# Layer 1's projection from float32r halves, with its weights loaded in the LoRA stage and every loop unrolled

### What does this kernel compute?

```python
x = x + _layernorm(_L0_attn_ref(_layernorm(x), L0_attn_Wq, L0_attn_Wk, L0_attn_Wv, L0_attn_Wo))
x = x + _layernorm(_L0_ffn_ref(_layernorm(x), W, b, A, Bm, Wr))
x = x + _layernorm(_L1_attn_ref(_layernorm(x), wq, wk, wv, wo))
x = x + _layernorm(_L1_ffn_ref(_layernorm(x), ...))

def _L1_attn_ref(x, wq, wk, wv, wo):
    q, k, v = (proj(wq), proj(wk), proj(wv))
    q, k = _apply_rope(q, sin, cos), _apply_rope(k, sin, cos)
    scores = jnp.einsum('bnth,bnsh->bnts', q, k) * (1.0 / math.sqrt(h))
    attn = jax.nn.softmax(jnp.where(causal, scores, -jnp.inf), axis=-1)
    return jnp.einsum('btc,dc->btd', einsum('bnts,bnsh->bnth', attn, v), wo)
```

### What does the change do?

Layer 1's projection is a new function. It keeps a high and a low float32r half of the transposed rows, of the value weights, and of each weight tile (a ring of three, made again in each chunk), and sums three float32r products in place of each float32 one. ScalarE makes the high halves, of the rotated queries and keys too, VectorE the low ones. Layer 1's weights are loaded during the LoRA stage, one stack of layer 1 is loaded in the projection in place of three, the others at attention's start, and the hardware loops over chunks are unrolled.

```diff
-def project(k, layer, w, kv_heads, scratch, units, stacks, next_w=None):
+def project(k, layer, w, kv_heads, scratch, units, stacks):
...
                 load_weights(k, sp, 0, w, w["late"], w["late_loaded"])
-                load_weights(k, sp, 1, next_w, FRONT, next_w["front_loaded"])
-                load_weights(k, sp, 1, next_w, next_w["late"], next_w["late_loaded"])
-            with sp.Fori(0, HALVES) as c:
+            for c in range(0, HALVES):
                 sends(sp, c)
...
+
+
+PART_RING = 3
...
+def project_halves(k, layer, w, kv_heads, scratch, units, stacks):
...
+        xh, xl = sb("x_high", [P, KT, CH], F32R), sb("x_low", [P, KT, CH], F32R)
+        if wide:
+            vh, vl = sb("v_high", [P, KT, CH], F32R), sb("v_low", [P, KT, CH], F32R)
...
+        wh = [sb(f"w_high{i}", [P, KT, P], F32R) for i in range(PART_RING)]
+        wl = [sb(f"w_low{i}", [P, KT, P], F32R) for i in range(PART_RING)]
...
+        turn_bank, qk_bank, v_bank = k.bank[0:2], k.bank[2:5], k.bank[5:7]
+        VALUES_BEHIND = [((t + 1) * QK) // TPC - 1 for t in range(TPC)]
...
+            ahead = (step for u in range(stacks["early"]) for step in stack_loads(sp, stacks, scratch, kv_heads, u, u))
+            each = -(-stacks["early"] * 4 * SLOTS // (2 * QK))
...
+            for n in range(N):
+                i = n % PART_RING
+                if n in (1, 3):
+                    pool_row_statistics(k, pool, s, (n // 2 + 2,))
+                pool.wait_ge(products, 2 * n + 2)
+                pool.tensor_tensor(straight[i][:, :], straight[i][:, :], swapped[i][:, :], ALU.add).then_inc(rotated, 1)
+                if n < QK:
+                    pool.wait_ge(rotated, n + 1)
+                    for j in range(n * 2 * stacks["early"] // QK, (n + 1) * 2 * stacks["early"] // QK):
+                        set_key_ones(pool, stacks, j)
+                        pool.wait_ge(stacks["rows_set"], j + 1)
...
+            def weight_high(n):
+
+                if n >= PART_RING:
+                    act.wait_ge(proj_ready, n - PART_RING + 1)
+                nc.scalar.activation(wh[n % PART_RING][:, :, :], weight(n % QK), ACT.Copy).then_inc(wh_ready, 1)
...
+            def part_high(n):
+
+                i = n % PART_RING
+                act.wait_ge(rotated, n + 1)
+                if n >= PART_RING:
+                    act.wait_ge(parts_sent[i], sent(n))
+                nc.scalar.activation(parts[i][:, 0, :], straight[i][:, :], ACT.Copy).then_inc(high_ready, 1)
...
+            def high_columns(c, t):
+
+                n = c * TPC + t
+                act.wait_ge(turned, n + 1)
+                if c > 0:
+                    act.wait_ge(proj_ready, c * QK)
+                    act.wait_ge(v_ready, n - TPC + 1)
...
+                nc.scalar.activation(xh[:, :, at], bank, ACT.Copy).then_inc(high_copied, 1)
...
+            for n in range(N):
+                c, m = divmod(n, QK)
+                if n + PART_RING < N:
+                    weight_high(n + PART_RING)
+                if n > 0:
+                    part_high(n - 1)
...
+                if c + 1 < NCH and m < TPC:
+                    if m == 0:
+                        act.wait_ge(s["rows_ready"], c + 2)
+                    normalize(c + 1, m)
+                if c + 1 < NCH and m == QK - 1:
+                    for t in range(TPC):
+                        high_columns(c + 1, t)
...
+            def turn(c, t):
+
+                n = c * TPC + t
+                pe.wait_ge(made, n + 1)
+                if n >= 2:
+                    pe.wait_ge(low_made if wide else high_copied, n - 1)
...
+            def values(c, t):
...
+                    for kt in range(KT):
+                        for i, (column, value) in enumerate(((xh, vh), (xh, vl), (xl, vh))):
+                            mm = nc.tensor.matmul(v_bank[t % 2][:, :], column[:, kt, t * P:(t + 1) * P], value[:, kt, :],
+                                                  start=(kt == 0 and i == 0), stop=(kt == KT - 1 and i == 2))
...
+            for t in range(TPC):
+                turn(0, t)
+            for n in range(N):
+                c, m = divmod(n, QK)
+                pe.wait_ge(wl_ready, n + 1)
+                if m == 0:
+                    pe.wait_ge(low_made, (c + 1) * TPC)
+                if n >= PART_RING:
+                    pe.wait_ge(proj_used, n - PART_RING + 1)
+                for kt in range(KT):
+                    for i, (weight_, column) in enumerate(((wh, xh), (wh, xl), (wl, xh))):
+                        mm = nc.tensor.matmul(qk_bank[n % PART_RING][:, :], weight_[n % PART_RING][:, kt, :], column[:, kt, :],
+                                              start=(kt == 0 and i == 0), stop=(kt == KT - 1 and i == 2))
+                mm.then_inc(proj_ready, 1)
+                for t in range(TPC - 1):
+                    if VALUES_BEHIND[t] == m:
+                        values(c, t)
+                if c + 1 < NCH and m == QK - 2:
+                    turn(c + 1, 0)
+                    turn(c + 1, 1)
+                if m == QK - 1:
+                    values(c, TPC - 1)
+                    if c + 1 < NCH:
+                        turn(c + 1, 2)
+                        turn(c + 1, 3)
+
...
+            def weight_low(n):
+
+                dve.wait_ge(wh_ready, n + 1)
+                nc.vector.tensor_tensor(wl[n % PART_RING][:, :, :], weight(n % QK), wh[n % PART_RING][:, :, :].bitcast(F32),
+                                        ALU.subtract).then_inc(wl_ready, 1)
...
+            def part_low(n):
+
+                i = n % PART_RING
+                dve.wait_ge(high_ready, n + 1)
+                nc.vector.tensor_tensor(parts[i][:, 1, :], straight[i][:, :], parts[i][:, 0, :].bitcast(F32), ALU.subtract
+                                        ).then_inc(parts_ready, 1)
...
+            def low_columns(c, t):
...
+                dve.wait_ge(high_copied, c * TPC + t + 1)
...
+            for n in range(N):
+                c, m = divmod(n, QK)
+                i = n % PART_RING
+                if n in (1, 3):
+                    dve_row_statistics(k, dve, s, loaded, (n // 2 + 2,))
+                at = slice(c % HALVES * CH, (c % HALVES + 1) * CH)
+                if n >= PART_RING:
+                    dve.wait_ge(parts_ready, n - PART_RING + 1)
+                dve.wait_ge(proj_ready, n + 1)
+                nc.vector.tensor_tensor(straight[i][:, :], qk_bank[i][:, :], cos[:, at], ALU.mult).then_inc(products, 1)
+                nc.vector.stream_shuffle(swapped[i][:, :], qk_bank[i][:, :], [r ^ (HD // 2) for r in range(32)]).then_inc(proj_used, 1)
+                if n + PART_RING < N:
+                    weight_low(n + PART_RING)
+                if n > 0:
+                    part_low(n - 1)
+                dve.wait_ge(proj_used, n + 1)
+                nc.vector.tensor_tensor(swapped[i][:, :], swapped[i][:, :], sin[:, at], ALU.mult).then_inc(products, 1)
+                if c + 1 < NCH and m == QK - 1:
+                    for t in range(TPC):
+                        low_columns(c + 1, t)
+            part_low(N - 1)
...
-                if isinstance(u, int) and u < SETS:
-                    sp.wait_ge(stacks["rows_set"], 2 * SETS)
+                if u < SETS:
+                    sp.wait_ge(stacks["rows_set"], 2 * u + 2)
...
+            for n in range(2 * stacks["early"], 2 * SETS):
+                set_key_ones(pool, stacks, n)
+                pool.wait_ge(stacks["rows_set"], n + 1)
...
-            for n in range(2 * stacks["early"], 2 * SETS):
-                set_key_ones(nc.vector, stacks, n)
...
-                with pool.Fori(1, NCH) as c:
+                for c in range(1, NCH):
...
-def ffn_lora(k, w):
+def ffn_lora(k, w, next_w):
...
+        @block.sync
+        def _(sp):
+            load_weights(k, sp, 1, next_w, FRONT, next_w["front_loaded"])
+            load_weights(k, sp, 1, next_w, next_w["late"], next_w["late_loaded"])
...
-        w1 = place_weights(k, w1_ctx, 1, shapes(HEADS), "right")
...
-                project(k, 0, w0, 8, scratch[0][0:2], units, stacks, w1)
+                project(k, 0, w0, 8, scratch[0][0:2], units, stacks)
...
-            ffn_lora(k, w0)
+            w1 = place_weights(k, w1_ctx, 1, shapes(HEADS), "right")
+            ffn_lora(k, w0, w1)
...
-        stacks = place_stacks(k, stacks_ctx, 1, HEADS, SETS)
-        project(k, 1, w1, HEADS, scratch[1][0:2], units, stacks)
+        stacks = place_stacks(k, stacks_ctx, 1, HEADS, 1)
+        project_halves(k, 1, w1, HEADS, scratch[1][0:2], units, stacks)
```

More of the change, by code:

```diff
@@ L166, in row_statistics, with dve_row_statistics @@
                 rstd_done=sem("rstd_done"), rows_ready=sem("rows_ready"))
-def dve_row_statistics(k, dve, s, loaded=None):
+def dve_row_statistics(k, dve, s, loaded=None, chunks=range(NCH)):
     nc = k.nc
-    for c in range(NCH):
+    for c in chunks:
         tiles = range(c * TPC, (c + 1) * TPC)
@@ L185, in dve_row_statistics, with pool_row_statistics @@
```

(14 more changed lines are left out.)

149 lines of the change are left out of this document (added).

### What did one profiled run look like?

The page is one execution under the profiler, slowest core; times in us unless marked ns, Lnnn a source line. Parts: engine busy times, 40 slices in busy tenths (PEclk is TensorE's granted clock), DMA queues, the critical chain, the costliest instruction groups (busy, mean ns, idle before and its releaser), DMA issues. The chain is left out here.

```text
span 1895.9 us, 35232 instructions
## 1 busy us (share of the span) xinstructions
PE 1760.4 (93%) x13696; PEld 1001.4 (53%) x13696; DVE 1310.1 (69%) x2152; ACT 919.6 (49%) x1154; POOL 478.4 (25%) x851
## 2 busy tenths in 40 slices
PE   6979999999999798899989999999987499999997
PEld 3544454454444454344444444455443278888886
DVE  5678999989943555455588999899919866545454
ACT  3205777777784343211126777777763333434332
POOL 4311222222221211433312222222226552000000
PEclk9977999999999899899959999999999699999999
DMA  8351233322300000225603455444234231000000
GB/s 324 127 126 24 39 49 53 55 44 39 54 4 1 0 1 0 78 89 136 174 2 52 57 70 70 61 57 62 36 96 117 55 78 39 23 1 23 1 23 23
DMA packets 57891, 112.04 MB, mean 59 GB/s; under 512 B 19687, under 2 KB 20727, under 8 KB 57224
## 3 DMA queue, kind: packets, MB, share of 16 engines
q1 hardware_dynamic: 54104, 98.81, 25.6%
q0 software_dynamic: 2048, 9.51, 1.7%
q10 hardware_dynamic: 1584, 1.57, 0.2%
HBM read 77.36 MB, written 32.51 MB: 58 GB/s over the span
## 5 line engine op out<-in xcount | busy, mean ns | idle before, releaser
L831 ACT ACTIVATE att_probs<-banks 128x1024 f32<-128x1024 f32 x576 | 587.5, 1026 | 297.0 <-PE banks L735 296.9
L873 DVE TENSOR_REDUCE att_chunk_max<-banks 128x2 f32<-128x1024 f32 (+2 forms) x640 | 628.7, 1010 | 68.2 <-PE banks L725 30.0
L672 POOL TENSOR_SCALAR_AFFINE_SELECT att_probs<-att_probs 128x256 f32<-128x256 f32 x512 | 199.6, 408 | 676.6 <-ACT att_probs L831 676.6
L758 PE MATMUL banks<-att_probs,att_v_unit 128*17 128x256 f32 (+1 forms) x5120 | 366.4, 368 | 0.9 <-POOL att_probs L672 0.3
L715 PE MATMUL banks<-att_k_stack,att_q_stack 48*128 48x512 f32 (+3 forms) x1536 | 312.8, 418 | 18.1 <-DVE att_chunk_max L873 9.2
L735 PE MATMUL banks<-att_q_stack,att_k_stack 50*128 50x512 f32 (+3 forms) x1536 | 294.6, 421 | 9.0 <-DVE att_chunk_max L873 6.9
L735 PEld LDWEIGHTS banks<-att_q_stack,att_k_stack 50*128 50x128 f32 x1536 | 132.2, 189 | 245.5 <-issue 176.8
L439 PE MATMUL banks<-proj_xT,w_front 128*128 128x512 f32 x416 | 186.8, 602 | 5.8 <-ACT proj_xT L234 5.8
L715 PEld LDWEIGHTS banks<-att_k_stack,att_q_stack 48*128 48x128 f32 x1536 | 155.8, 199 | 61.0 <-DVE att_chunk_max L873 18.5
L758 PEld LDWEIGHTS banks<-att_probs,att_v_unit 128*17 128x17 f32 x5120 | 91.5, 96 | 98.4 <-issue 71.9
L1533 PE MATMUL banks<-ffn_x_high,ffn_w_high 128*128 128x512 f32 (+1 forms) x352 | 139.2, 395 | 2.7 <-DVE ffn_x_low L1593 1.5
(11 more groups left out here) (145 smaller groups left out, 2278.9 us busy)
## 6 DMA issues: line engine op xcount, KB each, us to landing
att_q_stack<-q_parts SPq DMA_DIRECT2D x192, 128.0 KB, 4.8
q_parts<-proj_parts SPq DMA_DIRECT2D x32, 512.0 KB, 3.3
att_k_stack<-k_parts SPq DMA_DIRECT2D x96, 128.0 KB, 6.4
k_parts<-proj_parts SPq DMA_DIRECT2D x20, 512.0 KB, 2.7
att_k_stack<-k_parts SPq DMA_DIRECT2D x96, 64.0 KB, 4.5
gate_up_room<-in_qweight_gu SPq DMA_DIRECT2D x8, 688.0 KB, 5.3
x<-in_x SPq DMA_DIRECT2D x4, 1024.0 KB, 10.9
out<-x SPq DMA_DIRECT2D x16, 256.0 KB, 2.1
```

What stands on the lines that cost most here:

```text
L672: pool.affine_select(out=block, in_=block, compare_op=ALU.is_ge, fill=0.0, base=0, pattern=[[0, 2], [1, P]], channel_multiplier=-1).then_i ...
L758: mm = nc.tensor.matmul(out_bank[h][32 * j:32 * j + VW, a - h * 512:b - h * 512], v_unit[slot][:, kb, j % GV, :], probs[(base + s) % PROB_ ...
L831: nc.scalar.activation(probs[(c * NS + s) % PROB_SETS][p][:, :, :], ring[(begin + pos) % RING][:, :, :], ACT.Exp, scale=1 / HD ** 0.5).the ...
L873: r = nc.vector.reduce_max(tile[:, 2 * p:2 * p + 2, to:to + 1], banks[:, :, at:at + b - a], AX.X)
```

### How fast was the old version?

| | |
|---|---|
| time, median of 3 runs | 1892.51 us (1890.96 to 1895.24) |
| the profiled execution | 1897.66 us, span 1895.9 us |
| TensorE (PE) busy | 1760.4 us, 93% of the span |
| VectorE (DVE) busy | 1310.1 us, 69% |
| ScalarE (ACT) busy | 919.6 us, 49% |
| GpSimd (POOL) busy | 478.4 us, 25% |
| mean granted TensorE clock | 0.95 |

### What happened to the run time?

Run time went down by 1.2%.

The changed kernel took 1872.14 us, the median of 20 runs (1866.98 to 1891.03), against 1895.04 us (1890.04 to 1912.49, 20 runs) for the kernel before: 0.9878 of its time, 95% interval 0.9856 to 0.9900, or 22.9 us less. The profiled execution of the changed kernel took 1878.13 us (span 1876.4 us).

A forecast was written before the change was run, and what follows sets the result against it. TensorE was taken to bound layer 1's projection: 43 us saved on products, less 13 us for edges, start and semaphore clearing, gave 30 us. From 1892.5 us that made 1862 us, 8 times in 10 between 1848 and 1878.

The forecast's parts named there:

- The products: Layer 1's projection: three float32r matmuls replace each float32 one, 128 us in place of 171, saving 43 us.
- the end of the stage: Behind layer 1's projection: the semaphore clearing costs about 1 us.
- attention's head: Layer 1: two units' weights load while the head, bound by VectorE, works on unit 0; 2 us lost allowed.
- the edges: Projection's three chunk edges: VectorE's last tile and four subtractions outlast TensorE's value products by about 3 us each, 9 us.
- the start: Start of layer 1's projection: the first columns' low halves cost about 3 us.
- the unrolled loops: Stages of small chains: unrolling gives perhaps 2 us back.
- the way to the other side: Projection's edges idle TensorE until its clock falls to 0.50, VectorE and head late: 1898 us; slower 0.04.
- TensorE stays the limit of the projection: Layer 1's projection: VectorE needs 31 us a chunk against TensorE's 32 + 2.6 us, so TensorE only just limits.
- the weights loaded in the LoRA stage: LoRA stage: the weights moved there load where the DMA queues are idle.

### Why was the prediction right about the time and wrong about its parts?

The prediction was 1862 us, between 1848 and 1878, and faster with a chance of 0.93; the kernel took 1872.14 us, 22.9 us less than before where 30 were forecast. The direction and the range held. The sum did not hold term by term, and that it came this near is in part luck. The products saved 14 us less than forecast, the end of the stage cost 5 us more and attention's head 4 us more; against that the edges cost 7 us less, the start 1 us less, and the unrolled loops gave 4 to 8 us more.

**The main cause.** Layer 1's projection is bound by TensorE, and three float32r products cost it less than one float32 matmul: 0.68 us against 0.858 us, start to start at full clock. Its four chunks of products fell from 167.5 to 138.5 us, 29.0 us, and that is on the path. Of these, 9.5 us came back inside the stage and 5.8 us in attention's head behind it, and the unrolled loops brought 6.5 to 10 us: with the loops alone unrolled the kernel before took 1884.4 us in place of 1894.5, and with the loops put back outside the new projection the changed kernel took 1878.6 in place of 1872.1. So the new projection alone, with the later loads, is worth 13 to 16 us of the 22.9.

**The product term was mis-sized.** The forecast put the stage's products at 171 us before and 128 us after, a saving of 43 us. The 171 us added the busy times of two groups that alternate on one engine, and each counts the overlap of its last record with the other's first. By start distances it is 192 x 0.858 = 165 us. The 128 us came from a stretch of the last feed-forward stage with 450 matmuls in 100 us, 0.222 us each, a count that held 16 transposes beside 434 products; here a product takes 0.227 us, 131 us for 576. So 34 us at full clock, and 29.0 us measured: the transposes of six tiles now stand between the products, the first chunk, which begins at half clock, took 36.6 us where the third took 33.8 (43.1 and 41.5 before), and the second, behind the edge with the half clock, took 35.2. The Trainium skill, "TensorE: Matmul & The Clock Gate", section "Wait — 56ns, not 53.3ns?", has 215.7 ns from start to start for 512 columns at the full clock. This case's float32r products take 227 ns, so they are 5% above it.

**The edges.** Forecast was 9 us of idle time at three chunk edges; TensorE idles 2.7 us at each, 8.2 us in all, as forecast and for the reason forecast (VectorE's four column subtractions behind its last tile). But the edges cost 9.9 us before as well, transposes included, against 11.8 us after, so the net loss is only 1.9 us. The start, forecast at 3 us for the first columns' low halves, cost 1.6 us (6.9 in place of 5.3). What the prediction named as the way to the other side, a clock that falls at the edges, did happen in small: 3.4 us at half clock behind the first edge of the changed kernel, and 6.8 and 3.4 us behind two edges in the profiles of all four other kernels with the new projection.

**The end of the stage was the step that failed.** The prediction sized it at 1 us, for clearing semaphores. TensorE idled 7.0 us there where it had been 0.9: before, all of the last chunk's value products stood behind the last query and key tile and hid its rotation, split and sending; the change spreads them, so only a quarter is left there. With the value products put back behind the last tile the gap was 1.5 us, clearing included; the last chunk then took 2.5 us more, so some 3 us of the 6 came back.

**The head was mis-sized.** The prediction allowed 2 us for the later loads of two stacks, since the head works on the first unit meanwhile; the head took 5.8 us longer. The stacks' data kept TensorE waiting for only 0.5 us. What came late were the shift rows of the first unit, which the head stores and reads back. They go through the same queue and stood behind 24 loads of 128 KB, and TensorE waited 6.1 us; with one of the two stacks loaded behind them the head took 28.8 us in place of 34.5. The Trainium skill, "DMA: Bandwidth & Descriptors", section "Queues, rings and completion order", says that each DMA engine takes the descriptors of a ring in order; the trace agrees, with 8.7 us from the store's issue to the reading back behind the loads of both stacks and 2.6 us with those of one stack moved behind it.

**The loops were mis-sized.** The prediction allowed them 2 us, and the two runs above give 6.5 to 10. The LoRA stage fell from 114.7 to 108.9 us and layer 0's output stage from 70.5 to 67.7 us (107.6 and 69.0 with the loops alone unrolled); a LoRA tile took 6.49 us in the loop and 5.68 us without.

**What was right.** TensorE stays the limit of the projection and VectorE does not (116 us busy of 164); the granted clock is 1.00 in the body of the stage, from 815 to 924 us; the weights loaded in the LoRA stage cost nothing there: with the loops put back and the loads left in it, that stage took 114.5 us, as before.

Two things stay open. Without the two attentions the one pair of profiled executions differs by 26.2 us, and the medians by 22.9 us. And with both the end of the stage and the head mended, the kernel took 1867.6 us, 4.5 us less than the changed one, where the traces show 9 us taken out (some 3 in the stage, beside executions with the same clock, and 5.6 in the head); with six runs between 1859.5 and 1873.6 us a gain of 9 us and none at all are both within the interval.

### What carries over to other kernels?

Price a matmul by the distance between two starts, not by the busy time of its group over its count: groups that alternate each count the overlap. When a change reorders work at the end of a stage, ask what used to hide the last tile's chain on the other engines; and when loads move later, ask not only when their data is needed but what small, urgent transfer will stand behind them in the same queue. A hardware loop around a chain that passes between engines can cost more than its count suggests: here 13 loops of two or three turns were worth 10 us of 1895.

### What did the runs show of the hardware that was not expected?

Attention begins with a stretch at half clock whose length differs between executions of the same stage, and attention's time follows it. In layer 1, read from the granted clock of each profile:

| kernel | half clock ends, us after the first key score | first to last exponential, us |
|---|---|---|
| loops put back in the changed kernel | 10.9 | 416.0 |
| kernel before, loops unrolled | 12.0 | 417.5 |
| changed kernel | 15.5 | 417.2 |
| kernel before | 25.0 | 421.4 |
| changed kernel, value products last and shift rows ahead | 27.7 | 422.5 |
| changed kernel, shift rows ahead of the third stack | 38.4 | 427.0 |

From the first row to the last, 27.5 us more of half clock go with 11.0 us more of attention, 0.40 us for each. In layer 0 it is the same: the half clock ended 17.4 us after the first exponential before and 44.3 us after it in the changed kernel's profile, and the attention, with the same instructions, took 418.8 and 429.8 us. In four of the other profiled kernels it ended 9.0 to 10.5 us after it, and this attention took 415.4 to 416.1 us; so the 11.0 us are not the change's. This is why a single pair of times says little here: the 20 times of the changed kernel follow their mean granted clock, from 1867 us at 0.949 to 1891 us at 0.932. In the head VectorE is busy for 28.3 of 28.7 us at about half clock, so a faster TensorE would have little to gain there. If the half-clock stretch ends no sooner when idle time is taken out of the head or ahead of it, more of attention's body falls into it, and some of what was gained goes back. The profile of the kernel with the end of the stage and the head both mended is in line with that: 6.1 us less than the changed kernel in the projection and the head, and 5.3 us more in the attention behind them (422.5 against 417.2 us). But the length differs between executions anyway, and that its end does not move with the work was not tested.
